# A state-space scan kernel: preparation jobs moved to other units of the loop body

## What was changed

Three digit steps of B that stood two in one unit (one ahead of TensorE's sums and exponents, one behind) get a unit each, all behind; what follows them moves by one or two units. ScalarE copies the digit first and the C rows second, and the rows get a semaphore of their own, on which their store waits. The exponential of the rates moves from behind the last decays of a body to ahead of them, and the last dt job with its logarithm from unit 26 to unit 28. The first skip product moves from unit 10 to 8, the gate from 9 to 10, the second skip product from 11 to 12; on GpSimd, xhat moves from 8 to 7 and delta1 from 26 to 28.

```diff
@@ -75,11 +75,11 @@
     ASIDE = ()
     SUMS = 10
 
-    front = {1: "rest1_0", 3: "rest1_1", 22: "rest0_0", 24: "rest0_1"}
-    back = {0: "BC1_0", 1: "low1_0", 2: "BC1_1", 3: "low1_1", 4: "xc_0", 5: "xc_1", 7: "var_0", 8: "var_1", 9: "fold", 12: "xp_0", 13: "xp_1",
-            14: "cf_0", 15: "cf_1", 16: "cb_0", 17: "cb_1", 19: "dt0_0", 20: "dt0_1",
-            21: "BC0_0", 22: "low0_0", 23: "BC0_1", 24: "low0_1", 25: "dt1_0", 26: "dt1_1"}
-    everything = [jobs[k] for k in range(UNITS) for jobs in (front, back) if k in jobs]
+    jobs = {0: "BC1_0", 1: "rest1_0", 2: "low1_0", 3: "BC1_1", 4: "rest1_1", 5: "low1_1", 6: "xc_0", 7: "xc_1",
+            8: "var_0", 9: "var_1", 10: "fold", 12: "xp_0", 13: "xp_1", 14: "cf_0", 15: "cf_1", 16: "cb_0", 17: "cb_1",
+            19: "dt0_0", 20: "dt0_1", 21: "BC0_0", 22: "rest0_0", 23: "low0_0", 24: "BC0_1", 25: "rest0_1", 26: "low0_1",
+            27: "dt1_0", 28: "dt1_1"}
+    everything = [jobs[k] for k in range(UNITS) if k in jobs]
     own_jobs = [n for n in everything if n[:-2] in ("BC1", "rest1", "low1")]
     opening = [n for n in everything if n not in own_jobs]
     FULL = len(everything)
@@ -95,8 +95,8 @@
         def after(self, name, turn):
             return turn * len(self.names) + self.names.index(name) + 1
 
-    act_a = Ahead("rstd xn d_kept cf_exp cf_ln cb_exp cb_ln dt0_exp dt0_ln lr0 dt1_exp dt1_ln rates")
-    act_e = Ahead("lr1 z skip0 skip1")
+    act_a = Ahead("rstd xn d_kept cf_exp cf_ln cb_exp cb_ln dt0_exp dt0_ln lr0 rates dt1_exp dt1_ln")
+    act_e = Ahead("lr1 skip0 z skip1")
     pool_a = Ahead("xhat u0 u1 delta0 dx0 q0 delta1")
     pool_e = Ahead("dx1 q1")
 
@@ -148,6 +148,7 @@
             sem(n) for n in ("act_ahead", "act_early", "pool_ahead", "pool_early"))
         scanned, prod_ready, aside_ready, y_taken, summed = (
             sem(n) for n in ("scanned", "prod_ready", "aside_ready", "y_taken", "summed"))
+        rows_kept = sem("rows_kept")
         c_stored = [sem(f"c_stored{i}") for i in range(2)]
         c_here = [sem(f"c_here{i}") for i in range(ROWS)]
 
@@ -238,14 +239,14 @@
                             sp.dma_start(par[:, :], params[bass.ds(layer, 1), :, :].rearrange("o p w -> (o p) w")
                                          ).then_inc(par_loaded, 16)
                         if c == 4:
-                            sp.wait_ge(job_read, serial(t, "BC1_1", last))
+                            sp.wait_ge(rows_kept, t * 4 + 4)
                             store_rows(1)
                         if c == 14 and not last:
-                            sp.wait_ge(job_read, serial(t, "BC0_1"))
+                            sp.wait_ge(rows_kept, t * 4 + 6)
                             store_rows(0)
                         fetch(t, c, last)
 
-                sp.wait_ge(job_read, serial(-1, "BC0_1"))
+                sp.wait_ge(rows_kept, 2)
                 store_rows(0)
                 sp.wait_ge(c_stored[0], 32)
                 turn(0, False)
@@ -353,7 +354,7 @@
                         pe.wait_ge(pool_ahead, pool_a.after("u1", t))
                         product(w_dt[:, :], u[1][:, in_half(name)])
 
-                def job(t, name, first, last):
+                def job(t, name, last):
 
                     if name is None:
                         return
@@ -369,7 +370,6 @@
                         c = k // 2
                         if not (last and k + 1 >= UNITS):
                             inputs(t, k + 1, last)
-                        job(t, front.get(k), first, last)
                         if k % 2 == 0:
                             if c >= LATE:
                                 add_y(t, c - LATE)
@@ -377,7 +377,7 @@
                                 add_y(t - 1, c - LATE + COUPLES)
                         elif not (last and c + 2 >= COUPLES):
                             exponents(t, c + 2)
-                        job(t, back.get(k), first, last)
+                        job(t, jobs.get(k), last)
 
                 pe.wait_ge(loaded, 64)
                 pe.wait_ge(sel_set, 3)
@@ -426,8 +426,8 @@
 
                 def spread_rows(d, name):
 
-                    A(rows[d][PARTS:P, in_half(name)], pp[PARTS:P, :], ACT.Copy)
                     A(digit[:, :], pp[0:PARTS, :], ACT.Copy).then_inc(job_read, 1)
+                    A(rows[d][PARTS:P, in_half(name)], pp[PARTS:P, :], ACT.Copy).then_inc(rows_kept, 1)
 
                 def next_digit():
                     A(digit[:, :], pp[0:PARTS, :], ACT.Copy).then_inc(job_read, 1)
@@ -491,13 +491,15 @@
 
                 def between(t, k):
 
-                    if k == 8:
+                    if k == 9:
                         act.wait_ge(job_read, serial(t - 1, "var_1"))
                         A(rstd[:, :], rstd[:, :], ACT.Exp, scale=-0.5).then_inc(act_ahead, 1)
                     elif k == 11:
                         act.wait_ge(pool_ahead, pool_a.after("xhat", t))
                         A(xn[:, :], xn[:, :], ACT.Identity, bias=vec(V_LB), scale=vec(V_G)).then_inc(act_ahead, 1)
-                    elif k == 12:
+                    elif k == 13:
+                        if not (isinstance(t, int) and t == 0):
+                            act.wait_ge(act_early, act_e.after("skip1", t - 1))
                         A(d_kept[:, :], vec(V_D), ACT.Copy).then_inc(act_ahead, 1)
                     elif k == 15:
                         logarithm(t, "cf", 0)
@@ -510,10 +512,8 @@
                         if not (isinstance(t, int) and t == 0):
                             act.wait_ge(pool_early, pool_e.after("q1", t - 1))
                         scale_log(0).then_inc(act_ahead, 1)
-                    elif k == 26:
+                    elif k == 28:
                         logarithm(t, "dt1", 1)
-                    elif k == 28:
-                        A(rates[:, :], par[:, W_ALOG:W_ALOG + QUADS * P], ACT.Exp).then_inc(act_ahead, 1)
 
                 def early(t, k, first):
 
@@ -521,14 +521,14 @@
                         act.wait_ge(pool_early, pool_e.after("dx1", t))
                         act.wait_ge(pool_ahead, pool_a.after("q0", t))
                         scale_log(1).then_inc(act_early, 1)
-                    elif k == 9:
+                    elif k == 10:
                         nc.scalar.preload_act_table_set("silu_and_others")
                         if not first:
                             act.wait_ge(y_taken, t * GROUPS)
                         A(z, xp[:, :], ACT.Silu).then_inc(act_early, 1)
                         nc.scalar.preload_act_table_set("natural_log_exp_and_others")
-                    elif k in (10, 11):
-                        d = k - 10
+                    elif k in (8, 12):
+                        d = (k - 8) // 4
                         act.wait_ge(act_ahead, act_a.after("d_kept", t))
                         act.wait_ge(pool_ahead, pool_a.after(f"u{d}", t))
                         ge(act, y_taken, t * GROUPS)
@@ -544,14 +544,20 @@
                     else:
                         own(t, name, last)
 
+                def next_rates(body):
+
+                    ge(act, e_made, (body + 1) * UNITS)
+                    A(rates[:, :], par[:, W_ALOG:W_ALOG + QUADS * P], ACT.Exp).then_inc(act_ahead, 1)
+
                 def turn(t, first, last):
 
                     for k in range(UNITS):
+                        if k == 28 and not last:
+                            next_rates(t)
                         if k % 2 == 0 and not (last and k + 2 >= UNITS):
                             decay(t, k + 2)
                             decay(t, k + 3)
-                        job(t, front.get(k), last)
-                        job(t, back.get(k), last)
+                        job(t, jobs.get(k), last)
                         early(t, k, first)
                         if not last:
                             between(t + 1, k)
@@ -565,9 +571,10 @@
                       scale=con[0:PARTS, K_SPLIT + i:K_SPLIT + i + 1]).then_inc(sel_set, 1)
                 act.wait_ge(sel_set, 3)
                 for k in range(UNITS):
-                    for jobs in (front, back):
-                        if jobs.get(k) in opening:
-                            ahead(0, jobs[k])
+                    if jobs.get(k) in opening:
+                        ahead(0, jobs[k])
+                    if k == 28:
+                        next_rates(-1)
                     between(0, k)
                 for k in range(2):
                     decay(0, k)
@@ -604,7 +611,7 @@
 
                     body = t - 1
                     running = not (isinstance(body, int) and body < 0)
-                    if k == 8:
+                    if k == 7:
                         pool.wait_ge(act_ahead, act_a.after("rstd", t))
                         G.tensor_tensor(xn[:, :], xc[:, :], rstd[:, :], ALU.mult).then_inc(pool_ahead, 1)
                     elif k == 14:
```

## The program it belongs to

```python
def _ssm(x, dbc_w, dtp_w, dtp_b, A_log, Dp):
    A = -jnp.exp(A_log)
    dbc = jnp.einsum('bld,ed->ble', x, dbc_w)
    delta, Bm, Cm = jnp.split(dbc, [DT_RANK, DT_RANK + D_STATE], axis=-1)
    delta = jax.nn.softplus(jnp.einsum('blr,dr->bld', delta, dtp_w) + dtp_b)
    dA = jnp.exp(delta[..., None] * A)
    dBu = delta[..., None] * Bm[:, :, None, :] * x[..., None]

    def step(h, inputs):
        dA_t, dBu_t, C_t = inputs
        h = dA_t * h + dBu_t
        y = jnp.einsum('bdn,bn->bd', h, C_t)
        return (h, y)
    ...
    return y + x * Dp

def _block(x, p):
    ...
    xp = jnp.einsum('bld,ed->ble', xn, pw) + pb
    z = jax.nn.silu(xp)
    xf = jax.nn.softplus(jnp.einsum('bld,ed->ble', xp, cfw) + cfb)
    x1 = _ssm(xf, dbcw, dtpw, dtpb, alog, dp)
    xr = xp[:, ::-1, :]
    xb = jax.nn.softplus(jnp.einsum('bld,ed->ble', xr, cbw) + cbb)
    x2 = _ssm(xb, dbcw, dtpw, dtpb, alog, dp)[:, ::-1, :]
    return x1 * z + x2 * z + skip
```

## The kernel as it stood

| | us |
|---|---|
| median of 3 runs | 10251.36 |
| profiled execution, its own time | 10244.48 |
| its span in the trace | 10242.7 |
| busy in the span: PE, DVE, ACT, POOL | 7713.6, 6625.7, 5267.3, 6450.0 |
| one body, 3000.00 to 3112.40, busy: PE | 85.26 |
| PE weight loads | 25.47 |
| DVE | 84.52 |
| ACT | 73.00 |
| POOL | 94.47 |

### Its profile

How to read it: one execution, slowest core, us unless ns; L and a number is a source line. 1 busy time by engine, 2 the same in 40 slices (tenths; PEclk the granted TensorE clock), 3 DMA queues, 4 the chain that set the end, 5 groups by cost and what they waited for, 6 DMA issues and landing times. The chain is left out here.

```text
span 10242.7 us, 138402 instructions
## 1 busy us (share of the span) xinstructions
PE 7713.6 (75%) x45127; PEld 3308.8 (32%) x45127; DVE 6625.7 (65%) x7626; ACT 5267.3 (51%) x7189; POOL 6450.0 (63%) x3671
## 2 busy tenths in 40 slices
PE   0157777777777777777777769799969999985769
PEld 0112222222222222222222223233337777763522
DVE  8747777777777777777777763377735555544144
ACT  0046666666666666666666633277625544431123
POOL 0048888888888888888888873400037777763047
PEclk9669999999999999999999988699959999985579
DMA  0022222322322222232223330000032222220022
GB/s 10 0 75 85 82 80 85 84 80 82 86 82 80 84 86 81 81 86 82 81 81 86 83 77 2 11 1 1 1 31 27 27 27 27 27 25 6 0 71 89
DMA packets 258962, 561.44 MB, mean 55 GB/s; under 512 B 102018, under 2 KB 125570, under 8 KB 256434
## 3 DMA queue, kind: packets, MB, share of 16 engines
q1 hardware_dynamic: 211538, 540.50, 18.9%
q0 software_dynamic: 47136, 17.04, 3.7%
HBM read 504.92 MB, written 50.92 MB: 54 GB/s over the span
## 5 line engine op out<-in xcount | busy, mean ns | idle before, releaser
L588 POOL TENSOR_TENSOR hC<-h,Cb 128x1024 f32<-128x1024 f32 x1536 | 3584.4, 2354 | 600.6 <-PE y_ps L311 588.5
L670 DVE TENSOR_TENSOR_SCAN h<-dA,B_ps 128x512 f32<-128x512 f32 x1536 | 1769.8, 1203 | 797.0 <-PE B_ps L302 608.3
L670 DVE TENSOR_TENSOR_SCAN h<-dA,h,B_ps 128x512 f32<-128x512 f32 x1536 | 1861.4, 1263 | 611.3 <-PE B_ps L302 503.2
L409 ACT ACTIVATE dA<-ring 128x1024 f32<-128x1024 f32 x1536 | 1481.1, 1018 | 353.2 <-PE ring L287 352.6
L284 PE MATMUL ring<-delta,rates 32*128 32x512 f32 x6144 | 1025.1, 741 | 783.2 <-ACT dA L409 672.4
L2763 POOL DMA_INDIRECT g_got<-scratch_node,g_idx x1152 | 1148.9, 997 | 359.9 <-issue 350.7
L2813 PE MATMUL g_pick<-g_third,g_hot 128*128 128x256 bf16 x10752 | 1262.0, 275 | 0.0
L2813 PEld LDWEIGHTS g_pick<-g_third,g_hot 128*128 128x128 bf16 x10752 | 1019.8, 98 | 205.0 <-issue 81.1
L287 PE MATMUL ring<-q,stk 32*128 32x512 f32 x6144 | 949.6, 692 | 0.0
L311 PE MATMUL y_ps<-hC,stk 128*32 128x512 f32 x6144 | 827.7, 611 | 78.0 <-DVE x_sb L712 67.6
L2859 ACT ACTIVATE g_hot<-g_fill 128x512 bf16<-128x512 f32 x896 | 485.8, 594 | 651.0 <-PE g_fill L2796 649.2
(11 more groups left out here) (506 smaller groups left out, 12353.9 us busy)
## 6 DMA issues: line engine op xcount, KB each, us to landing
Cb<-scratch_c_rows SPq DMA_DIRECT2D x3072, 128.0 KB, 2.7
eb_share<-scratch_gate_rows SPq DMA_DIRECT2D x128, 256.0 KB, 3.5
par<-in_ssm SPq DMA_DIRECT2D x48, 643.5 KB, 3.9
scratch_edge<-g_out SPq DMA_DIRECT2D x64, 384.0 KB, 2.3
g_got<-scratch_node,g_idx POOLq DMA_INDIRECT x1152, 2.6
scratch_c_rows<-rows SPq DMA_DIRECT2D x192, 64.0 KB, 2.4
scratch_place<-s_zero SPq DMA_DIRECT2D x4, 1024.0 KB, 10.9
g_tgt<-scratch_place SPq DMA_DIRECT2D x1, 4096.0 KB, 14.6
```

Source lines behind the costliest of these rows:

```text
L409: A(dA[k % DECAYS][:, :], ring[k % 2][:, :], ACT.Exp, scale=-1.0).then_inc(e_read, 1)
L588: G.tensor_tensor(in_two(hC[k % OUTS]), in_two(hst[k % STATES]), spread(k), ALU.mult).then_inc(prod_ready, 1)
L670: V.tensor_tensor_scan(out[:, ::step], dA[k % DECAYS][:, halves[dh]][:, ::step], B_ps[k % 2][:, ::step], begin, ALU.mult, ALU.add).then_in ...
```

## Measured

Run time went down by 3.4%.

With the change the kernel takes 9908.14 us, median of 4 runs (9888.99 to 9934.11), against 10254.13 us before. The ratio is 0.9662 (95% interval 0.9624 to 0.97), 3.4% faster; the forecast was 10100 us with a range of 9970 to 10240.

A forecast was written before the change was run, and what follows sets the result against it. Pace was taken as set by how evenly ScalarE's preparation lies between its exponential pairs; gaps shrink 7.3 us, net 3.2 us a body, times 48 is 154: 10251 - 154 = 10097 us. Predicted 10100 us, range 9970 to 10240.

The forecast's parts named there:

- What bounds the stage: State-space stage, 112.6 us a body: pace set by how evenly ScalarE's preparation lies between its pairs of exponentials.
- The digit gaps late in the body: Gaps between ScalarE's pairs that hold the digit steps, 7.2 and 8.4 us: shrink by 2.1 and 2.2 us.
- The start of the body: Gaps from units 0, 2 and 4 together: shrink by 0.5 us a body.
- What is given back: 1.3 us in the gap now holding gate and table loads, 1.2 and 1.6 where last dt work and logarithm stand.
- the sum of 3.2 us a body: Gaps shrink by 7.3 us less what is given back: net 3.2 us a body, times 48 is 154 us.
- The gate and skip products: Gap with gate and table loads, 8.4 us, shrinks by 1.5, its neighbour before by 1; 1.3 us given back.
- The rates: Their 0.63 us stand ahead of the last pair instead of behind; TensorE needs both, so they gain nothing.
- The strongest way to the other side: Jobs at odd units behind TensorE's exponent product make ScalarE wait: 1.5 us more a body, 10320 us; chance 0.09.

## Afterwards

### Why the prediction was partly right: the digit steps were the right cause, the sum came to half

A gap here is the time from one pair of ScalarE's decay exponentials to the next; gaps are averages over 28 bodies. The exponents are TensorE's products that the next pair waits for; they take 2.0 us at a granted clock of 2.4 GHz and up to 3.8 at 1.2.

**Main cause.** The gain comes from giving each digit step of B a unit of its own, so that fewer hand-offs between ScalarE and TensorE lie between two pairs. In the gap from unit 22 ScalarE now makes two copies with one wait for TensorE, where it made four with two waits. With exponents that take 2.0 us both times, this gap falls from 7.21 to 4.87 us, the next from 8.39 to 5.89, and that from unit 0 from 6.80 to 5.30. Together that is 6.3 us a body, where the whole change gives 6.9. With two steps put back into one unit and all else as changed, a body took 112.55 us and the kernel 10217.68 us (ratio 0.9979), as slow as before within a quarter of a per cent; the change has 105.76 us a body, the kernel before 112.64. A version that differs from that one only in the unit of the last step took 104.05 us. Not all of these 8.5 us is the order of the work: at 2.4 GHz in both, the gaps from units 0, 22 and 24 give 0.8, 0.3 and 2.3 us; the other 5.1 stand for the most part in gaps where the slower version's exponents ran at 1.2 GHz, or right behind one.

**What bounds the stage: right.** The prediction said that the pace is set by how evenly ScalarE's preparation lies between its pairs of exponentials, with GpSimd busiest but idling 18 us of 112.6. After the change GpSimd is as busy as before (94.32 us in a body of 105.81) and a body takes 6.88 us less; no engine did less work.

**The digit gaps late in the body: right in the body that was read, 1.4 us short on average.** Forecast 2.1 and 2.2 us shorter. In a body with exponents at 2.4 GHz they are 2.34 and 2.50 shorter; on average 3.19 and 2.50 (8.06 to 4.87, 8.39 to 5.89), since in 8 of 28 bodies before the first gap was 10.2 us, with exponents at 1.2 GHz. That term stood nowhere in the sum. Putting the last part of the body back as it was cost 4.6 us a body.

**The start of the body: the term that was mis-sized most.** It was put at 0.5 us. The three gaps from units 0 to 6 went from 19.26 to 16.47 us, 2.79 less. In the first of them one digit step fewer stands, as late in the body; in the third two digit steps took the place of two jobs of the normalization (xc), which moved into the gap from unit 6. That gap was forecast 1.0 us shorter and became 0.59 longer. Taken together the four were put at 1.5 us and gave 2.20.

**What is given back: 4.1 us forecast, 2.95 measured.** The gap that took the gate grew by 0.93 (forecast 1.3), those at units 26 and 28 by 1.55 and 0.47 (forecast 1.2 and 1.6).

**The step that fails: the sum of 3.2 us a body, against 6.83 in the same gaps.** It lacks 0.7 us at the start (units 0 to 6), 1.4 at the late digit gaps, 1.15 of what is given back, and 0.4 elsewhere. It was read from single gaps of one body, in a loop whose bodies took 110.3 to 115.5 us, and it put the clock at nothing. It also added the gaps as if they were independent. Undone one at a time in the changed kernel, the split (6.8 us a body), the last part of the body (4.6) and the gate with the skip products (2.7) come to 14.1 us, twice the whole, though the first two overlap.

**The gate and skip products: a term that doesn't stand alone.** Forecast from their gaps and the neighbour's: 1.5 + 1.0 - 1.3 = 1.2 us net. The gap that lost the gate did shrink as forecast, by 1.63 (1.5), but the three from units 6 to 12 together by 0.1 only. Yet put back in the changed kernel gate and skip products cost 2.7 us a body (108.44), and moved alone in the kernel before they made it slower: 117.22 us a body, 10431.89 us, ratio 1.0138. There TensorE was busy 4.1 us a body more, with the same matmuls, at a mean granted clock of 0.88 instead of 0.93, and, apart from the gap that took the gate from its neighbour (14.41 us for the two, 14.37 before), the gaps that grew are those whose exponents ran at 1.2 GHz.

**The rates: right.** The prediction gave them nothing, since their 0.63 us stand in front of TensorE's next exponents either way. With the rates behind the pair again a body took 105.91 us, 0.15 more.

**The strongest way to the other side: it didn't come.** The prediction named as its risk the steps that now stand behind TensorE's exponents, for which ScalarE waits in order, at 1.5 us more a body. Such waits are there (1.96 us in the late digit gap), and this placement isn't free: with the first digit step ahead of TensorE's sums or exponents again, and the last still in its own unit, the kernel took 9845.71 us, 1.7 us a body less than the change. So the change would have gained more without the move behind; 1.0 us of it stands in the gap from unit 24, with exponents at 2.4 GHz in both, and in the rest the clock has a part. What the change gained from the split was far larger. The order of digit and rows, and GpSimd's two moved jobs, were not tried alone.

**The clock.** From before to after it explains little: TensorE's busy time is 85.8 us a body before and 1924.07 / 22.7 = 84.8 after, 1.0 of 6.88 us. It is a larger part of what the digit split does by itself: with two steps in a unit TensorE was busy 1902.42 / 21.32 = 89.2 us, with the last step moved 1945.92 / 23.07 = 84.4, and by the gaps up to 5.1 of those 8.5 us go with slow exponents. One gap shows it without any change of order: from unit 22, with the same 1.65 us wait of TensorE, it is 7.40 us in 16 bodies whose exponents took 2.09 + 1.93 us at 1.2 GHz, and 5.14 in the 12 with 1.14 + 1.04 at 2.4 GHz. The Trainium skill, "TensorE: Matmul & The Clock Gate", section "HAM oscillation — how this bites in real kernels", tells of a loop that waits in every pass and finds the clock lowered each time it resumes; by that section the lost time is half of the time spent at the lower rate. The traces agree with the first in part: in the changed kernel the exponents in the gaps from units 16, 18 and 30 take 3.6 or 3.7 us in each of 28 bodies, but with two digit steps in a unit those in the gap from unit 22 do so in 16 of 28 only. They agree with the second: 1.84 of 4.02 us are lost. The cause of the fall stays open, since no run holds the clock while it changes the order, and in the gap from unit 4 (2.2 of the 8.5 us) the slower version had no body at 2.4 GHz to compare.

### What to carry to other kernels

When two engines hand one buffer back and forth in order, count the hand-offs that lie between two launches of the work that the others live on, and spread them: a digit gap here became 1.5 to 2.5 us shorter, at the same clock, when it lost a step. Don't sum gaps of one body as if they were independent, and take averages over many bodies: undo each part alone, since a move that gains with the others in place (2.7 us) may lose without them (4.6 us). And compare the same matmuls at the same granted clock before believing that a wait was to blame: here one wait of 1.65 us stood in a gap of 5.14 us and in one of 7.40.

### What the runs showed of the hardware that was not expected

- One program's bodies differ though their instructions don't: 110.3 to 115.5 us before, 106.7 to 113.3 with the last part put back. After the change the fourth and fifth body took 102.7 us each, with TensorE busy 80.0 at a clock of 0.98, and all from the sixth on 105.8, with 84.7 at 0.94. In the kernel before, the body from 1993.53 us took 115.29 us with TensorE busy 88.17 at a clock of 0.91, the next 110.48 with 84.48 at 0.94:

```profile
1993.53:2108.82 115.29, 88.17 (x462) 26.08 (x462) 84.43 (x79) 72.99 (x93) 94.43 (x42) 0.91 0.28 81
2108.82:2219.30 110.48, 84.48 (x462) 25.57 (x462) 84.32 (x79) 72.92 (x94) 94.45 (x42) 0.94 0.29 84
```

  The other engines' busy times agree within 0.2 us; only TensorE's differs, by 3.7 of the 4.8 us.
- A switch of ScalarE's table costs 1.28 us and no more here: from the end of the copy at 3008.48 us to the gate's start at 3009.79 there are 1.31 us. The Trainium skill, "ScalarE: Activation LUTs", section "What ACT_TABLE_LOAD costs", gives about 1283 ns for the load and some 1380 ns of drain beside it; the load agrees, the drain doesn't show in this trace, and the measurement decides.
